# A fused scan and routed-expert kernel: tiles staggered by one more step, a shorter choice of experts, and work moved between engines

### Which function is being tuned?

```python
x = layernorm(x + ssm(x))                    # (2, 2048, 256)
x = layernorm(x + ffn(x))

def ssm(x):                                  # d_state 128
    xB = einsum('bsd,nd->bsn', x, B)
    state = tanh(state @ A.T + xB[:, t])     # a step for every position t
    y = einsum('bsn,dn->bsd', states, C) + D * x + x
    return layernorm(y) * gamma + beta

def ffn(x):                                  # 8 experts of 256 -> 128 -> 256
    scores = sigmoid(x @ router_weight.T)
    choice = scores + correction_bias
    # of two groups of four experts, the one whose two best have the greater sum
    # of the other group the choice is set to 0
    topk = top_k(where(group_mask, choice, 0), 2)
    w = scores[topk] / (sum(scores[topk]) + 1e-20)
    routed = sum over the two of w * (silu(x @ w_gate[e]) * (x @ w_up[e])) @ w_down[e]
    return routed + (silu(x @ sw_gate) * (x @ sw_up)) @ sw_down
```

### What was edited?

The plan is put in another order (projection and low parts of a group ahead of the moments; the turn of a tile ahead of the up-projection of the tile before it; norms and sends one and two steps later). The choice is made from the sums of the 12 pairs, by their maximum. The scatter takes the tanh of the logits along in the rows, and the weights are made of it in the tiles, from 1 + tanh, on VectorE; the weighing on GpSimd goes. Five of the eight residual additions go from VectorE to GpSimd and three into later periods. The work on the down weights comes ahead of the first projection, its high half on VectorE instead of ScalarE. The loads are reordered. A test that the smaller score of every chosen pair is above zero is added (`least`), and one of the counts in each table.

```diff
-            for i in range(NT + 8):
+            for i in range(NT + 6):
                 def of(name, lag):
                     return [(name, i - lag)] if 0 <= i - lag < NT else []
-                out = of("gp", 1) * (i % 2) + of("u", 1) + of("us", 1) + of("uh", 1) + of("v", 2) + of("ve", 2) + of("t", 0) + of("te", 0)
-                out += of("vl", 2) + of("d", 3) + of("dz", 3)
-                z, y = i - 3, i - 4
-                if 0 <= z < NT and ENDS[end_of[z]][-1] == z:
-                    out.append(("rr", end_of[z]))
-                if 0 <= y < NT and ENDS[end_of[y]][-1] == y:
-                    out += [("o", j) for j in ENDS[end_of[y]]] + [("os", j) for j in ENDS[end_of[y]]]
+                out = of("gp", 1) * (i % 2) + of("t", 0) + of("te", 0) + of("u", 1) + of("us", 1) + of("uh", 1)
+                out += of("v", 2) + of("ve", 2) + of("vl", 2) + of("d", 3) + of("dz", 3)
+                def ended(name, lag):
+                    j = i - lag
+                    return [(name, end_of[j])] if 0 <= j < NT and ENDS[end_of[j]][-1] == j else []
+                def done(name, lag):
+                    return [(name, j) for j in range(NT) if i == ENDS[end_of[j]][-1] + lag + ENDS[end_of[j]].index(j)]
+                out += ended("rr", 3) + done("o", 4) + done("os", 5)
...
-        scan(T4)
+        scan(2)
+        put(("dm", 0), ("ds", 0), ("dc", 0), ("dh", 0))
+        scan(2)
         put(("A", 0), ("M", 0), ("r", 0), ("S", 0), ("b", 0), ("B", 0), ("R", 0))
         scan(T4)
-        put(("dm", 0), ("A", 1), ("ds", 0), ("X", 0, 0), ("X", 0, 1))
+        put(("X", 0, 0), ("X", 0, 1))
         def period(p):
             g, o = p - 1, p - 2
             n = 2 * g
-            more = p + 1 < G
-            put(("M", p), ("r", p))
-            if p == 1:
-                put(("dc", 0))
+            put(("A", p), ("Y", g, 0), ("Y", g, 1), ("M", p), ("r", p))
             if o >= 0:
                 put(("P", o))
+            put(("T", g, 0), ("K", g, 0))
+            scan()
+            put(("T", g, 1), ("K", g, 1))
+            if o >= 0:
+                put(("E", o), ("V", o, 0), ("V", o, 1), ("V", o, 2))
+            put(("S", p))
+            scan()
+            put(("U", n), ("s", n), ("L", g), ("Q", g))
+            scan()
+            put(("U", n + 1), ("s", n + 1), ("b", p), ("H", n), ("W", n))
+            scan()
+            put(("B", p), ("R", p), ("H", n + 1), ("Z", n), ("W", n + 1))
+            if o >= 0:
+                put(("V", o, 3))
+            if p == 1:
+                put(("dl", 0))
+            if EARLY <= p + 3 < G:
+                put(("res", p + 3))
+            put(("D", g), ("Z", n + 1), ("X", p, 0), ("X", p, 1))
+        def last_period(p):
+            g, o = p - 1, p - 2
+            n = 2 * g
+            put(("A", p), ("Y", g, 0), ("Y", g, 1), ("M", p), ("r", p), ("P", o))
             for half in range(2):
-                if more:
-                    scan()
-                put(("Y", g, half), ("T", g, half), ("K", g, half))
-            if o >= 0:
-                put(("E", o), *[("V", o, t) for t in range(T4)])
+                put(("T", g, half), ("K", g, half))
+            put(("E", o), *[("V", o, t) for t in range(T4)])
             put(("S", p), ("U", n), ("s", n), ("L", g), ("Q", g), ("U", n + 1), ("s", n + 1))
-            if more:
-                scan()
-            put(("b", p), ("H", n), ("W", n), ("B", p), ("R", p), ("Z", n), ("H", n + 1))
-            if more:
-                scan()
-            put(("W", n + 1))
-            if p == 1:
-                put(("dh", 0), ("dl", 0))
-            if more:
-                put(("A", p + 1))
-            else:
-                put(("meet", 0))
-            put(("D", g), ("w", g), ("X", p, 0), ("X", p, 1), ("Z", n + 1))
-        for p in range(1, G):
+            put(("b", p), ("H", n), ("W", n), ("D", g), ("P", g), ("H", n + 1), ("Z", n), ("W", n + 1), ("E", g), ("Z", n + 1))
+            put(("V", g, 0), ("V", g, 1), ("B", p), ("R", p), ("V", g, 2), ("V", g, 3), ("X", p, 0), ("X", p, 1))
+        for p in range(1, G - 1):
             period(p)
+        last_period(G - 1)
         assert not steps
         put(*[("ld", j) for j in range(NT)])
         g, n = G - 1, 2 * G - 2
-        put(("P", g - 1))
-        for half in range(2):
-            put(("Y", g, half), ("T", g, half), ("K", g, half))
-        put(("E", g - 1), *[("V", g - 1, t) for t in range(T4)])
+        put(*[("N", 0, part) for part in range(5)])
+        put(("Y", g, 0), ("T", g, 0), ("K", g, 0))
+        put(*[("N", 0, part) for part in range(5, PARTS)])
...
-        put(*[("N", 0, part) for part in range(PARTS)])
-        put(("H", n), ("H", n + 1), ("W", n), ("D", g), ("Z", n), ("W", n + 1), ("w", g))
-        amid = {0: [("P", g)], 1: [("E", g), *[("V", g, t) for t in range(T4)], ("Z", n + 1)]}
+        put(("H", n), ("W", n), ("H", n + 1), ("D", g), ("Z", n), ("W", n + 1), ("meet", 0))
+        amid = {0: [("P", g)], 1: [("E", g), ("Z", n + 1), *[("V", g, t) for t in range(T4)]]}
         amid.update({2 + part: [("N", 1, part)] for part in range(PARTS)})
+        amid[2 + PARTS] = [("least", 0)]
...
-        TURN_C_AT, WMAX_AT = 5, 19
+        TURN_C_AT, WMAX_AT, WTOP_AT = 9, 22, 24
...
-            load_x(0)
-            load_x(1)
+            for n in range(3):
+                load_x(n)
             sp.dma_start(gamma_bc[:, :], gamma.partition_broadcast(P)).then_inc(vecs_in, 16)
             sp.dma_start(beta_bc[:, :], beta.partition_broadcast(P)).then_inc(vecs_in, 16)
             sp.dma_start(cbias_bc[:, :], correction_bias.partition_broadcast(P)).then_inc(vecs_in, 16)
+            load_x(3)
             sp.dma_start(C_sb[:, :, :], C.rearrange("(k p) n -> p k n", p=P)).then_inc(Cr_in, 16)
             sp.dma_start(rw_sb[:, :], router_weight).then_inc(Cr_in, 16)
-            load_x(2)
-            load_x(3)
             load_weights(0)
             load_x(4)
+            load_x(5)
             load_weights(1)
-            load_x(5)
-            sp.dma_start(D_bc[:, :], D.partition_broadcast(P)).then_inc(D_in, 16)
-            sp.dma_start(D_col[:, :], D.rearrange("(k p) -> p k", p=P), allow_slow_non_contiguous=True).then_inc(D_in, 16)
             load_x(6)
             load_x(7)
             load_weights(2)
+            sp.dma_start(D_bc[:, :], D.partition_broadcast(P)).then_inc(D_in, 16)
+            sp.dma_start(D_col[:, :], D.rearrange("(k p) -> p k", p=P), allow_slow_non_contiguous=True).then_inc(D_in, 16)
...
-            def residual(n):
-                dve.wait_ge(xT_turned, T4 * (n + 1))
-                tt(xres[:, n * T4:(n + 1) * T4, :], xres[:, n * T4:(n + 1) * T4, :],
-                   beta_bc[:, :].unsqueeze(1).to_broadcast([P, T4, DM]), ALU.add).then_inc(res_done, 1)
-            dve.wait_ge(vecs_in, 16 * NVEC)
-            residual(0)
-            residual(1)
             dve.wait_ge(Cr_turned, 1)
             nc.vector.tensor_copy(rwT[:, :, :].rearrange("p k n -> p (k n)"),
                                   ps_mats[1][:, KT * P:KT * P + KT * E]).then_inc(Cr_done, 1)
             nc.vector.tensor_copy(CT[:, :, :].rearrange("p k n -> p (k n)"),
                                   ps_mats[1][:, 0:KT * P]).then_inc(Cr_done, 1)
-            residual(2)
             dve.wait_ge(Cr_done, 2)
             greatest(2)
             dve.wait_ge(w_in[0], 16 * 2)
             greatest(0)
-            residual(3)
             dve.wait_ge(w_in[1], 16 * 2)
             greatest(1)
-            residual(4)
             scales()
             split(2, 1)
             split(0, 2)
-            residual(5)
             split(1, 3)
...
+            def by_pair(dst, of, T, op):
+                of = of.rearrange("p t (q a) -> p t q a", q=2)
+                dst = dst.rearrange("p t (q c) -> p t q c", q=2)
+                at = 0
+                for a in range(EPG - 1):
+                    n = EPG - 1 - a
+                    last = tt(dst[:, :, :, at:at + n], of[:, :, :, a:a + 1].to_broadcast([P, T, 2, n]), of[:, :, :, a + 1:EPG], op)
+                    at += n
+                return last
             def choose(g):
                 done = 0
-                def then(ins, wait=True):
+                def then(ins):
                     nonlocal done
                     done += 1
                     ins.then_inc(choice_step, 1)
-                    if wait:
-                        dve.wait_ge(choice_step, g * CHOICE_STEPS + done)
+                    dve.wait_ge(choice_step, g * CHOICE_STEPS + done)
                 tiles_ = slice(g * T4, (g + 1) * T4)
                 dve.wait_ge(th_done, g + 1)
-                ranked(T4, th[:, tiles_, :], then)
-                for t in range(T4):
-                    then(nc.vector.max(top8[:, t, :], choice[:, t, :]), wait=(t == T4 - 1))
-                if g:
-                    dve.wait_ge(gates_ready, g)
```

(117 more changed lines are left out.)

44 lines of the change are left out of this document (6 added, 38 removed).

### What does the profiler show before the change?

The page is one execution under the profiler, slowest core; times in us unless marked ns, Lnnn a source line. Parts: engine busy times, 40 slices in busy tenths (PEclk is TensorE's granted clock), DMA queues, the critical chain, the costliest instruction groups (busy, mean ns, idle before and its releaser), DMA issues.

```text
span 338.1 us, 7484 instructions
## 1 busy us (share of the span) xinstructions
PE 260.3 (77%) x2253; PEld 217.1 (64%) x2253; DVE 237.0 (70%) x876; ACT 150.4 (44%) x343; POOL 156.7 (46%) x292
## 2 busy tenths in 40 slices
PE   5799997886988878886637667888888888888810
PEld 4699986775877777776525446666666666676600
DVE  4266979769787879697898365987667676677730
ACT  2355513472444453535352033655556545646520
POOL 3103002116575757575754341556465555555652
PEclk9899999696999999999967697999999999999975
DMA  5899900000302021121203681244453433440110
GB/s 176 261 290 293 380 20 2 0 2 0 131 14 115 32 98 63 65 87 43 108 21 129 188 266 58 65 126 128 126 145 112 124 119 108 108 135 28 44 41 5
DMA packets 20425, 36.00 MB, mean 106 GB/s; under 512 B 2836, under 2 KB 9501, under 8 KB 20384
## 3 DMA queue, kind: packets, MB, share of 16 engines
q1 hardware_dynamic: 15904, 22.69, 23.0%
q0 software_dynamic: 4480, 12.79, 10.0%
HBM read 19.20 MB, written 17.32 MB: 108 GB/s over the span
## 4 chain that ended last, share of the span: by engine, by line
PE 46%; DVE 13%; ACT 11%; issue 10%; SPq 6%; another core or an unknown queue 5%; POOL 4%; DMA 2%; POOLq 0%; ACTq 0%; DVEq 0%
PE bank L683 16%; PE bank L622 6%; PE bank L524 4%; ACT xTt L854 4%; SPq L428 3%; PE bank L579 3%; PE bank L567 3%; PE bank L564 3%; PE bank L634 2%; PE bank L713 2%; PE bank L531 2%; POOL out_dram L1504 2%; DVE st L1029 2%; ACT thT L866 2%
## 5 line engine op out<-in xcount | busy, mean ns | idle before, releaser
L683 PE MATMUL bank<-w,xTt 128*128 x480 | 64.7, 279 | 20.7 <-ACT xTt L854 14.9
L683 PEld LDWEIGHTS bank<-w,xTt 128*128 128x128 f16 x480 | 42.2, 99 | 42.4 <-issue 36.6
L1504 POOL DMA_INDIRECT out_dram<-xT,where x40 | 40.9, 1022 | 35.1 <-ACT xT L876 29.0
L524 PE MATMUL bank<-xT,BT 128*128 128x128 f32 x256 | 42.7, 292 | 6.7 <-ACT states L808 6.7
L1255 DVE SCALAR_TENSOR_TENSOR th_<-bank,tw,tsg 128x128 f32<-128x128 f32 x80 | 24.4, 346 | 28.8 <-ACT tsg L860 22.7
L1490 POOL DMA_INDIRECT xs_dram<-rows,slot_i x32 | 33.5, 1048 | 19.4 <-issue 8.9
L860 ACT ACTIVATE tsg<-bank,g_un 128x256 f32<-128x256 f32 x40 | 18.9, 473 | 51.9 <-PE bank L683 49.9
L524 PEld LDWEIGHTS bank<-xT,BT 128*128 128x128 f32 x256 | 35.7, 202 | 8.6 <-ACT states L808 8.4
L1447 POOL TENSOR_TENSOR rstd<-mv,eps 128x2 f32<-128x2 f32 (+1 forms) x36 | 9.4, 260 | 59.3 <-DVE mv L1274 22.8
L713 PE MATMUL bank<-wd,thT 128*128 x240 | 33.4, 276 | 0.6 <-DVE thT L1260 0.6
L1451 POOL TENSOR_TENSOR rstd<-rstd,neghalf 128x2 f32<-128x2 f32 (+1 forms) x36 | 31.8, 884 | 0.6
(11 more groups left out here) (201 smaller groups left out, 556.5 us busy)
## 6 DMA issues: line engine op xcount, KB each, us to landing
xT<-xs_dram SPq DMA_DIRECT2D x40, 262.0 KB
rows<-in_L_attn_x_dram SPq DMA_DIRECT2D x7, 512.0 KB, 5.8
xs_dram<-cmp SPq DMA_DIRECT2D x1, 3144.0 KB, 15.0
wd<-in_L_ffn_w_down_dram SPq DMA_DIRECT2D x1, 1024.0 KB, 8.1
out_dram<-xT,where POOLq DMA_INDIRECT x40, 2.4
rows<-in_L_attn_x_dram SPq DMA_DIRECT2D x2, 256.0 KB, 3.2
xs_dram<-rows,slot_i POOLq DMA_INDIRECT x32
xs_dram<-cmp SPq DMA_DIRECT2D x1, 262.0 KB, 16.2
```

Source lines behind the costliest of these rows:

```text
L524: pe.matmul(scan_bank(s)[:, 0:P], BT[:, k, :], xT[:, k, tile, :], start=(k == 0), stop=False)
L683: last = pe.matmul(ps_tu(j)[:, r, :, :].rearrange("p w i -> p (w i)"), xTt[:, j % 2, 2 * px + k, :], w16[:, pw, bass.ds(e, 1), k, :, :].re ...
L1504: nc.gpsimd.indirect_dma_start(out=out_rows, out_offset=bass.IndirectOffsetOnAxis(ap=where[:, j:j + 1], axis=0), in_=trow(j)[:, DM:2 * DM] ...
```

### How long did it take before?

| | |
|---|---|
| time, median of 3 runs | 337.26 us (335.37 to 338.15) |
| profiled execution | 339.81 us, span 338.1 us |
| TensorE busy (PE) | 260.3 us, 77% |
| VectorE busy (DVE) | 237.0 us, 70% |
| ScalarE busy (ACT) | 150.4 us, 44% |
| GpSimd busy (POOL) | 156.7 us, 46% |
| chain that ended last | PE 46%, DVE 13%, ACT 11%, issue 10%, SP queue 6% |

### What did the forecast say?

Bounds: scan by TensorE and ScalarE steps and loads, groups by a loop with VectorE fullest, tiles by TensorE. Terms -9, -3, -8, -1.5 and +2.5 us gave 337 - 19 = 318 us, range 306 to 330.

### Did it help?

The edit saved 4.5% of the run time.

The changed kernel takes 322.21 us (median of 10 runs, 321.17 to 323.43) against 337.53 us before (10 runs, 335.37 to 339.59). The ratio is 0.9547, with a 95% interval of 0.952 to 0.9575: 15.3 us faster. The profiled execution took 321.9 us, span 320.1 us.

The account below looks back on a forecast made before the run.

Parts of the forecast that it names:

- The mechanism was the one forecast: In the 40 tiles: TensorE waits 14.9 us for the turned tile's copy; turning a whole tile ahead can remove it.
- The tiles were summed at -8 us: In the 40 tiles: the 14.9 us wait can go, VectorE gets 0.4 us more a tile; counted -8 us.
- VectorE would get near its limit: In the tiles, strongest way to slower: VectorE becomes the limit, each tile grows 0.4 us, 345 us; slower had chance 0.06.
- some 0.75 us: In the tiles: four more dependent VectorE operations per pair cost some 0.75 us, or 0.4 us a tile.
- The groups were summed at -9 us: In seven groups: 1.3 us net gain in each, since three take a residual of 1.2 us back; -9 us.
- a choice that is 1.6 us shorter in each: In the groups: the choice falls from seventeen short VectorE instructions to six, so some 1.6 us go per group.
- -3 us for two groups with long serial work: Group after the first and the one making the first table: their long serial work is moved, -3 us.
- the forecast of +2.5 us for the work on the down weights: Ahead of the first moments: the down weights' maximum, 2.3 us, and its first half move there, costing +2.5 us.
- the forecast of -1.5 us: At the end: GpSimd takes up the last pair's scale 2.9 us after its moments, behind two sends; new order -1.5 us.

### Why was the prediction right in the sum and wrong in its parts?

The forecast was 318 us, range 306 to 330; it took 322.2 us, from 337.5. The direction and the size of the sum hold. The parts were made up otherwise.

- **The main cause is the stagger of the tiles.** With the new order of the tiles alone, and all else as before, the kernel took 319.5 us, 18 us less than before; with all of the change but that order it took 335.7 us, 2 us less. The mechanism was the one forecast: TensorE waited 14.9 us for the copy of the turned tile, which stood only one down-projection ahead of its use, and 0.5 us after. All its idle time ahead of the up-projections was 20.7 us before, 1.1 us with the new order alone, and 18.8 us with all of the change but that order. The tiles fell by 17.0 us from first to last with the new order alone, from 118.8 to 101.8 us.
- **The tiles were summed at -8 us and measured -8.7 us, of two parts that both came out larger.** The forecast let 14.9 us go and so, by its -8, VectorE take about 7 us back. The stagger gave 17.0 us, and the rest of the change took 8.3 us back (110.1 us from first to last tile in the changed kernel, 101.8 with the stagger alone). Of the 8.3 us a test that the forecast left out holds 2.9 us, and the division of the weights 2.7 us (107.4 us without it, by the trace); the 2.7 us left were not tried. That VectorE would get near its limit was in the forecast. In the changed kernel TensorE waits 9.7 us in all for VectorE's product, where it was 0.3 us before and 3.8 us with the new order alone. The weights of a pair on VectorE before, from their first row to the next product:

```profile
254.58 0.17 DVE L1243 TENSOR_TENSOR tgate<-lookup,xT 128x32 f32<-128x32 f16 x1
...
255.11 0.61 DVE L1255 SCALAR_TENSOR_TENSOR th_<-bank,tw,tsg 128x128 f32<-128x128 f32 x2
```

A pair on VectorE after:

```profile
241.37 0.61 DVE L1287 SCALAR_TENSOR_TENSOR th_<-bank,tw,tsg 128x128 f32<-128x128 f32 x2
241.90 0.41 DVE L1292 TENSOR_TENSOR thT<-bank,thT 128x256 f16<-128x256 f32 x1
242.23 0.47 DVE L1300 SCALAR_TENSOR_TENSOR xT<-bank,y_un,xT 128x256 f32<-128x256 f32 x1
...
242.80 0.43 DVE L1304 BATCH_NORM_STATS2 st<-xT 128x6 f32<-128x256 f32 x1
243.26 0.18 DVE L1306 BATCH_NORM_AGGREGATE mv<-st 128x2 f32<-128x6 f32 x1
243.37 0.25 DVE L1266 SCALAR_TENSOR_TENSOR tgate<-xT,lookup 128x16 f32<-128x16 f32 x2
...
243.65 0.19 DVE L1272 TENSOR_REDUCE tscore<-tgate 128x4 f32<-128x32 f32 x1
...
243.87 0.16 DVE L1274 SCALAR_TENSOR_TENSOR ttotal<-tscore 128x2 f32<-128x2 f32 x1
...
244.06 0.17 DVE L1276 RECIPROCAL ttotal<-ttotal 128x2 f32<-128x2 f32 x1
...
244.27 0.22 DVE L1279 SCALAR_TENSOR_TENSOR tw<-tscore,u_inv,ttotal 128x4 f32<-128x4 f32 x1
244.63 0.61 DVE L1287 SCALAR_TENSOR_TENSOR th_<-bank,tw,tsg 128x128 f32<-128x128 f32 x2
...
245.30 0.20 PEld L710 LDWEIGHTS bank<-ident,th_ 128*128 128x128 f32 x2 [0.26 <-DVE th_ L1287]
```

From 241.37 to 244.63 us VectorE goes from one operation to the next without a wait, and at 245.30 TensorE's turn has waited 0.26 us for it (the row of its weight loads has that). The weights take 244.63 - 243.37 = 1.26 us of a pair of 5.26 us, where it was 255.11 - 254.58 = 0.53 us before: 0.73 us more, as the forecast's "some 0.75 us" had it. Their seven small operations, of 2 to 32 elements, cost 0.15 to 0.22 us each (the row of 0.25 us holds two that overlap). The Trainium skill, "VectorE: DVE Perf Modes", section on the TRN2 errata, says that an operation from SBUF pays a fixed extra latency whatever its size; the trace agrees that there is a fixed part, with 0.17 us for a reciprocal of 2 elements and 0.43 us for the moments of 256, and can't show what it would be without that latency. Leaving out sum and reciprocal alone took the usual pair from 5.26 to 5.10 us, which is what it is with the stagger alone, and the time to 320.7 us, so the division is part of the loss, by the trace. Without the stagger the same weights cost nearly nothing, 0.08 us a pair, since VectorE then had idle time.
- **A term was missing: the added test.** The new test of the smaller chosen score was not in the sum. VectorE runs it between two tiles for 2.9 us, and with the test left out the kernel took 319.4 us, 2.9 us less, and the step between these tiles 3.26 us instead of 6.19. With VectorE setting the pace here, the test cost its whole length.
- **The groups were summed at -9 us, mostly from a choice that is 1.6 us shorter in each, and -3 us for two groups with long serial work; the size holds, the cause does not.** The choice fell from 2.8 to 1.1 us, as forecast. But with the old choice put back the kernel took 327.3 us, 5.1 us more: 2.2 us of it over the seven steps from group to group, 0.3 us each, and 3.1 us behind the last group's first moments. In the middle groups most of the shorter choice is hidden, since VectorE then waits for ScalarE, 0.28 and 0.95 us in one group of the trace. Putting the low parts (what the f16 copy of a row leaves over, needed for the turn) back behind the moments cost about 4 us (326.7 us by its ratio). The groups did shrink, by 11.5 us from the first group's norm to the last one's, from the choice, this order and the other moves together (the work on the down weights, the residuals, the weighing that left GpSimd); those were not tried one by one.
- **Ahead of the groups** the forecast of +2.5 us for the work on the down weights was close: +2.9 us. TensorE waits 3.9 us there for the maximum, and from 44 to 49 us, busy all the time, it runs at a granted clock of 0.50, which is 1.2 GHz. In the kernel before both stood behind the first group: a wait of 1.4 us for the maximum, and a clock of 0.53 from 60 to 66 us. So a part of what the groups gain from mark to mark seems only to have moved ahead of them; this is read from the traces.
- **At the end** the forecast of -1.5 us was wrong, it is +0.9 us. GpSimd takes up the last scale 2.1 us behind the moments instead of 2.9, but the later sends leave four of them behind it where there were two, 1.3 us each. The order of the tiles does this: from the last tile to the end it is 15.1 us with that order alone, and 14.3 us, as before, with all of the change but that order.
- **Between the last group and the first tile** there is only a small gain, -1.5 us. The new order of the tiles alone gains 4.4 us there (40.8 instead of 45.2 us), so the rest of the change loses 2.9. The second moments of the last group come 12.6 us behind its first ones (151.10 to 163.69 us) where it was 7.5 us before, since choice, ranks and shared expert of the group before were put ahead of them. TensorE idles for 8.6 us and then runs at a lower clock:

```profile
163.69 0.36 DVE L1052 BATCH_NORM_AGGREGATE mv<-st 128x2 f32<-128x6 f32 x4
...
170.34 1.04 PE L591 MATMUL bank<-ident,rows 128*128 128x128 f16 x8 [8.61 <-DVE rows L1057]
...
174.74 2.77 PE L634 MATMUL bank<-xT,w 128*128 128x256 f16 x12
```

This is read from the trace and was not tried. The lower clock itself is not new: in the kernel before the granted clock was 0.58, 0.84, 0.73 and 0.83 in the four stretches of 10 us from 170 to 210 us, and in the changed kernel it is back at 1.00 from 180 us on.

All that is not the stagger thus gains in the groups and gives it back. Against the stagger alone, trace by trace, it is -10.1 us in the groups, +3.0 us ahead of them, +2.9 us between the last group and the first tile, and +8.3 us in the tiles. On top of the stagger it made the kernel slower by the medians, 322.2 us against 319.5 us, but the intervals of the two ratios (0.952 to 0.9575 and 0.9437 to 0.9535) overlap a little, so this is not clear of the noise. That the sum came so near is in part luck: the stagger gave more than was counted, and the rest less.

### What carries over to other kernels?

Where an engine waits a little at every step of a loop for a copy that was started one step too late, start the copy a whole step earlier; here that took 0.5 us off each of the later tiles. Before work is moved into that loop, ask which engine will set the pace once the wait is gone: the longer weights cost 0.08 us a pair while VectorE had idle time; with VectorE full, the division in them cost 0.16 us a pair, and weights, test and what else came took back 8.3 of 17 us. A gain that is read from the place where time was lost need not have its cause there; one part of the change alone, and the change without that part, tell it.

### What did the hardware show beyond what was expected?

A small operation of GpSimd took some nine times as long beside a long one of VectorE. The scale of two elements of a column took 0.22 us where no long operation of VectorE ran beside it, in the traces of all six experiments; here with all of the change but the order of the tiles:

```profile
32.17 0.22 POOL L1475 TENSOR_SCALAR D_col<-D_col 128x2 f32<-128x2 f32 x1
```

It took 0.88 us before, beside an addition of two tiles on VectorE:

```profile
28.46 1.21 DVE L993 TENSOR_TENSOR rows<-rows,beta_bc 128x1024 f32<-128x1024 f32 x1
...
28.87 0.88 POOL L1435 TENSOR_SCALAR D_col<-D_col 128x2 f32<-128x2 f32 x1
```

And it took 2.06 us after, beside the split of the weights, which VectorE began at 33.12 us:

```profile
33.12 1.42 DVE L984 TENSOR_SCALAR w<-w,wscale 128x2304 f16<-128x2304 f32 x1
33.15 2.10 POOL L1477 TENSOR_SCALAR D_bc<-D_bc 128x256 f32<-128x256 f32 x1 [7.43 <-DMA D_col<-in_L_attn_D_dram]
...
34.57 2.63 DVE L986 SCALAR_TENSOR_TENSOR w<-w,wscale 128x2304 f16<-128x2304 f32 x1
...
35.22 2.06 POOL L1478 TENSOR_SCALAR D_col<-D_col 128x2 f32<-128x2 f32 x1
```

The Trainium skill, "GPSIMD Engine Reference", section Specifications, says that GpSimd shares its SBUF interfaces with VectorE and contends with instructions that have two SBUF inputs or run in a two-port mode; the rows agree, at 0.88 and 2.06 us against 0.22. In both cases it ends 0.08 us behind VectorE's operation (29.75 against 29.67 us, 37.28 against 37.20), as if it had been held until then; this is read from two rows and was not tried.

TensorE's clock: in the two stretches after the last group, with TensorE busy 1.10 us of the first 10, the granted clock was 0.59 and 0.55, so mostly at 1.2 GHz of 2.4, also while it was busy again, 7.12 us of the second 10. Twelve matmuls of the shared expert took 2.77 us at 174.74 us, and 1.47 us at 152.66 us, where the granted clock was 1.00.

```profile
160.00:170.00 10.00, 1.10 (x4) 0.68 (x4) 8.99 (x39) 2.39 (x5) 5.36 (x8) 0.59 0.16 65
170.00:180.00 10.00, 7.12 (x66) 5.75 (x67) 4.07 (x14) 3.82 (x7) 0.44 (x1) 0.55 0.57 172
```
